# Streaming 96 columns in the gate products, the memories' keys and the memories' outputs of a two-layer tower

### Which function is being tuned?

```python
gates = softmax(x1 @ gate_w.T + gate_b)             # layer 0: 8 experts, w_gate0
probs = softmax(x @ w_gate)                         # layer 1: 4 memories, w_gate1
k = einsum('mbtd,mdk->mbtk', tx, w_k)               # keys, a 256x128 matrix per memory
# gated linear attention per memory and head; its outputs are A @ v, 64 columns a head
scores = softmax(xt @ Wr)                           # layer 1: 8 experts, w_r
```

### Which lines change?

Three gate products stream 96 columns of their pack from the gate's first column on (before: 8, 4 and 8), in place of the gate's own columns alone. The products of keys and of outputs, 64 columns each, stream up to 96, into the columns that the next product then writes; the last of a row stays at 64. The results that are read are unchanged. `w_r` moves inside its pack, so that enough columns follow it.

```diff
--- before.py
+++ after.py
@@ -72,6 +72,7 @@
 
 
 FILL_A = 96
+FILL_G = 96
 
 TILES = (2 * B * S + NE1 * 127) // 128
 FULL = -(-B * S // 128)
@@ -87,10 +88,9 @@
             ("ln1_w", E), ("ln1_b", E), ("ln2_w", E), ("ln2_b", E)],
     "l1": [("w_gate1", KC * MEM), ("w_g", KC * E), ("wq", KC * 128), ("wks", KC * 128), ("wvs", KC * E),
            ("wk", KC * MEM * 128), ("wv", KC * MEM * E), ("bgk", DECAYS), ("w_o", KC * E),
-           ("norm_w", E), ("upto", TOK), ("same", TOK), ("seq9", 1), ("iota64", SLOT),
+           ("norm_w", E), ("w_r", KC * NE1), ("upto", TOK), ("same", TOK), ("seq9", 1), ("iota64", SLOT),
            ("window_m", MCOLS), ("window_s", DALL - DM),
-           ("hsel", H1), ("bmask9", 3 * SEQS), ("bmask17", SEQS),
-           ("w_r", KC * NE1)],
+           ("hsel", H1), ("bmask9", 3 * SEQS), ("bmask17", SEQS)],
 }
 PACKS["route"] = [("turner", 128), ("tri", TOK), ("ones", TOK), ("eight", NE1), ("valid", GROUPS), ("step_g", NE1 * GROUPS), ("step_e", NE1),
                   ("fills", FULL), ("tile_no", TILES)]
@@ -401,6 +401,13 @@
 
             def chunks(x, tk, n=KC):
                 return [x[:tk, c * 128:(c + 1) * 128] for c in range(n)]
+
+            def gate_product(u, tk, w, n):
+
+                for c in range(KC):
+                    last = mm(PS[u][:tk, 0, 0:FILL_G], xT[u][:, c * TOK:c * TOK + tk],
+                              view(C[w], c * n, [1, FILL_G]), start=(c == 0), stop=(c == KC - 1))
+                return last
 
             def rows_product(u, tk, bank, w, n, lo=0):
 
@@ -515,7 +522,7 @@
                 yield
                 pe.wait_ge(landed["l0f"], 16)
                 pe.wait_ge(turn_copied["f"], nth(i, 2, TC, u))
-                rows_product(u, tk, 0, C["w_gate0"], NE0).then_inc(gate["f"], 1)
+                gate_product(u, tk, "w_gate0", NE0).then_inc(gate["f"], 1)
                 for j in range(4):
                     yield
                     if j == 3:
@@ -541,7 +548,7 @@
                 yield
                 pe.wait_ge(landed["l1"], 16)
                 pe.wait_ge(turn_copied["b"], nth(i, 0, TB, u))
-                rows_product(u, tk, 0, C["w_gate1"], MEM).then_inc(gate["b"], 1)
+                gate_product(u, tk, "w_gate1", MEM).then_inc(gate["b"], 1)
                 rows_product(u, tk, 1, C["w_g"], E).then_inc(g_prod, 1)
                 yield
                 pe.wait_ge(by_step, nth(i, 0, 1, u))
@@ -589,8 +596,9 @@
                     mm(PS[u][:, 1, 0:256], C["wq"][:, c * 128:(c + 1) * 128], xg[u][:, c * 256:(c + 1) * 256], start=(c == 0), stop=(c == KC - 1))
                 for m in range(MEM):
                     for c in range(KC):
-                        last = mm(PS[u][:, 1, 256 + m * SLOT:256 + (m + 1) * SLOT], C["wk"][:, (c * MEM + m) * 128:(c * MEM + m + 1) * 128],
-                                  xg[u][:, c * 256 + m * SLOT:c * 256 + (m + 1) * SLOT], start=(c == 0), stop=(c == KC - 1))
+                        n = min(FILL_G, (MEM - m) * SLOT)
+                        last = mm(PS[u][:, 1, 256 + m * SLOT:256 + m * SLOT + n], C["wk"][:, (c * MEM + m) * 128:(c * MEM + m + 1) * 128],
+                                  xg[u][:, c * 256 + m * SLOT:c * 256 + m * SLOT + n], start=(c == 0), stop=(c == KC - 1))
                 last.then_inc(qm_prod, 1)
                 yield
                 for m in range(MEM):
@@ -662,8 +670,9 @@
                 pe.wait_ge(qm_copied, nth(i, 1, 2, u))
                 for mp in range(PAIRM):
                     for hd in range(H1):
-                        last = mm(PS[u][:, 1, mp * E + hd * DV:mp * E + (hd + 1) * DV], AbM[u][:, (mp * H1 + hd) * 128:(mp * H1 + hd + 1) * 128],
-                                  vM[u][:, mp * E + hd * DV:mp * E + (hd + 1) * DV], start=True, stop=True)
+                        n = min(FILL_G, E - hd * DV)
+                        last = mm(PS[u][:, 1, mp * E + hd * DV:mp * E + hd * DV + n], AbM[u][:, (mp * H1 + hd) * 128:(mp * H1 + hd + 1) * 128],
+                                  vM[u][:, mp * E + hd * DV:mp * E + hd * DV + n], start=True, stop=True)
                 last.then_inc(om_prod, 1)
                 yield
                 pe.wait_ge(dexped, nth(i, 2, SB, u))
@@ -688,7 +697,7 @@
                 turn(u, tk, "b", chunks(xn[u], tk))
                 yield
                 pe.wait_ge(turn_copied["b"], nth(i, 2, TB, u))
-                rows_product(u, tk, 0, C["w_r"], NE1).then_inc(gate["b"], 1)
+                gate_product(u, tk, "w_r", NE1).then_inc(gate["b"], 1)
 
             def once():
                 pe.wait_ge(landed["gk"], 16)
```

### Where does the old version spend its time?

How to read it: one execution, slowest core, us unless ns; L and a number is a source line. 1 busy time by engine, 2 the same in 40 slices (tenths; PEclk the granted TensorE clock), 3 DMA queues, 4 the chain that set the end, 5 groups by cost and what they waited for, 6 DMA issues and landing times. The chain is left out here.

```text
span 995.1 us, 17079 instructions
## 1 busy us (share of the span) xinstructions
PE 846.9 (85%) x6160; PEld 591.1 (59%) x6161; DVE 528.3 (53%) x1543; ACT 368.5 (37%) x1014; POOL 187.0 (19%) x227
## 2 busy tenths in 40 slices
PE   5688989879889879889879999799675679999991
PEld 4557748648657657567567577465352346666660
DVE  1347475555675665664664665645535234444444
ACT  1324515315335144145145154142122335555550
POOL 2001312202203013012113022022130700000044
PEclk8789998998999989889989889887796889999996
DMA  9600000010000000000100000000545511111133
GB/s 372 243 16 2 2 6 2 1 37 1 2 6 2 20 18 1 6 1 1 36 2 2 6 2 1 5 2 6 206 175 165 201 45 46 42 42 53 42 103 119
DMA packets 25225, 50.75 MB, mean 51 GB/s; under 512 B 4678, under 2 KB 21164, under 8 KB 23612
## 3 DMA queue, kind: packets, MB, share of 16 engines
q1 hardware_dynamic: 19724, 39.39, 11.2%
q0 software_dynamic: 3840, 4.49, 1.7%
q10 hardware_dynamic: 1584, 5.83, 1.6%
HBM read 37.64 MB, written 12.03 MB: 50 GB/s over the span
## 5 line engine op out<-in xcount | busy, mean ns | idle before, releaser
L1358 PE MATMUL ps<-arena,xsT 128*128 (+1 forms) x264 | 126.7, 604 | 0.2 <-DVE xsT L1519 0.2
L408 PE MATMUL ps<-arena,xT 128*119 128x256 f32 (+4 forms) x360 | 96.2, 394 | 26.7 <-ACT xT L715 15.8
L891 POOL TENSOR_TENSOR rstd<-ve,roots 119x1 f32<-119x1 f32 (+1 forms) x60 | 34.6, 576 | 295.2 <-DVE ve L965 295.2
L408 PEld LDWEIGHTS ps<-arena,xT 128*119 128x119 f32 (+1 forms) x360 | 60.0, 208 | 50.4 <-ACT xT L715 16.3
L524 PE MATMUL ps<-arena,xT 128*119 128x512 f32 (+1 forms) x160 | 89.9, 702 | 0.0
L715 ACT ACTIVATE xT<-ps 128x238 f32<-128x238 f32 x70 | 25.9, 370 | 136.5 <-PE ps L399 136.5
L1358 PEld LDWEIGHTS ps<-arena,xsT 128*128 128x128 f32 x264 | 48.8, 195 | 36.1 <-issue 34.5
L1373 PE MATMUL ps<-arena,hmT 128*128 (+1 forms) x264 | 62.5, 379 | 0.7 <-ACT hmT L1440 0.7
L1373 PEld LDWEIGHTS ps<-arena,hmT 128*128 128x128 f32 x264 | 50.1, 190 | 21.6 <-issue 15.6
L1489 POOL DMA_INDIRECT token_rows<-expert_out,posu x20 | 22.6, 1130 | 163.2 <-DMA expert_out<-y 157.4
L1045 DVE TENSOR_REDUCE mxh<-ps 119x4 f32<-119x476 f32 (+1 forms) x80 | 43.9, 598 | 17.0 <-issue 9.1
(11 more groups left out here) (295 smaller groups left out, 1725.3 us busy)
## 6 DMA issues: line engine op xcount, KB each, us to landing
arena<-in_experts SPq DMA_DIRECT2D x6, 1536.0 KB, 14.7
arena<-in_experts ACTq DMA_DIRECT2D x3, 1536.0 KB, 15.9
arena<-in_l SPq DMA_DIRECT2D x1, 3882.0 KB, 27.6
arena<-in_patches SPq DMA_DIRECT2D x10, 357.0 KB, 3.2
expert_rows<-zeros SPq DMA_DIRECT2D x24, 128.0 KB, 4.7
xs<-expert_rows SPq DMA_DIRECT2D x24, 128.0 KB, 2.1
expert_out<-y SPq DMA_DIRECT2D x24, 128.0 KB, 1.7
arena<-in_l SPq DMA_DIRECT2D x1, 2789.0 KB, 13.0
```

Source lines behind the costliest of these rows:

```text
L408: last = mm(PS[u][:tk, bank, lo:lo + n], xT[u][:, c * TOK:c * TOK + tk], w[:, c * n:(c + 1) * n], start=(c == 0), stop=(c == KC - 1))
L891: G.tensor_tensor(rstd[u][:tk, :], ve[u][:tk, :], roots[:tk, 0:1], ALU.pow).then_inc(rstd_ready[half], 1)
L1358: last = mm(PS[u][:, 1 + p, :], xsT[u][:, c * 128:(c + 1) * 128], view(arena[:], e_at + (p * KC + c) * FF, [1, FF]), start=(c == 0), stop= ...
```

### How long did it take before?

| what | value |
|---|---|
| median of three runs | 1004.52 us (1001.69 to 1004.65) |
| the profiled execution | 996.94 us, its span 995.1 us |
| PE (TensorE) busy over the span | 846.9 us, 85% |
| PEld (weight loads) busy | 591.1 us, 59% |
| DVE, ACT, POOL busy | 53%, 37%, 19% |
| mean granted clock of TensorE | 0.908 of full speed |
| memories' outputs, 64 columns, mean of one, 150 to 690 us | 277 ns |
| gate of layer 1, 4 columns, mean of one, 150 to 690 us | 328 ns |
| PE waits, 150 to 690 us, longest sum | 18.1 us in 7 waits for DVE xn |

### What happened to the run time?

The edit saved 1.1% of the run time.

The kernel after took 993.17 us (median of four runs, 991.41 to 994.43), the kernel before 1004.59 us beside it (1001.69 to 1007.53): a ratio of 0.9885, with a 95% interval of 0.9852 to 0.9918. The change makes the kernel 1.15% faster, about 11.4 us. The forecast was 1005.5 us.

What follows compares the result with a forecast made beforehand. TensorE was taken to bound the loop; about 2 us for added columns and likely under 1 us of gate latency, with the clock falls staying, gave 1005.5 us, between 1000.0 and 1009.0 us.

Steps and rivals of the forecast that it cites:

- Where it acts: Loop over groups of seven sequences: TensorE sets the pace, so whatever lengthens keys and memories' outputs is paid in full.
- The cost of the added columns: Widened instructions: 0.2 us a group, about 2 us over ten; later gate ends at most 2 us more, likelier under 1.
- The clock: After TensorE's gaps: widened gates come once the clock has fallen, so falls to 1.2 GHz stay, give or take one or two.
- The price of a fall: Loop half turns: 70.40 us without a clock fall, 71.30 us with one, so a fall costs 0.9 us.
- strongest way to be wrong: Around TensorE's gaps: added columns keep the clock up, some six falls vanish, others recover earlier, 998 us; faster by over 0.3%: 0.22.

### Why was the prediction wrong?

The measured cause: the clock recovers earlier. TensorE's clock falls to 1.2 GHz after thin stretches (1.70 us busy of 3.50 ahead of one in the first trace of before), about where a gate product starts, and stays there for a while, called a low stretch here. Of the falls in eight traces, 36 came from 0.4 us before to 0.1 us after the start of the layer 0 gate product. The 16 with 8 columns in that product lasted 6.8 us, the 20 with 96 columns 3.4 us, without exception. With only the three gates widened the kernel took 990.75 us, with only the keys and outputs widened 1005.21 us, against 1004.64 us of the kernel before. With the layer 0 gate alone it took 995.09 us, and with the last gate alone 1005.93 us (1005.08 us before, beside it), no gain. Two settled half turns took 143.3 to 143.5 us in every kernel with 8 columns in the layer 0 gate and 140.0 us in every one with 96 (a half turn leads from one group of seven sequences to the next).

**Where it acts.** The prediction held that TensorE sets the pace in the loop. Right: PE was busy 15.3 us less than in a typical trace of before, 1006.21 us long, and the span fell by 14.8 us.

**The cost of the added columns, put at 2 us and some latency.** About right in its sum, not in its parts. The keys' and outputs' instructions cost nothing (sixteen keys take 1.73 us at either width, with weight loads busy throughout); with only these widened the ratio was 1.0029, with 1.0 inside its interval. The four instructions of a gate became 0.05 to 0.07 us longer at full clock (the last gate 0.49 us in place of 0.42) and about 0.1 us at half clock (the layer 0 gate 0.91 in place of 0.82), at most 3 us over thirty, part of it beside waits.

**The clock: "The widened gates come behind the gap, when the clock has already fallen ... so I expect these falls to stay".** This is the step that failed. The falls did stay: 18 between 76 and 692 us after, 16 and 19 in two traces before. But their length didn't, and the prediction counted falls without asking what ends one. That the gates run in the low stretch, taken as the reason why they couldn't help, is why the layer 0 gate does: its width there decided whether the stretch lasted 3.4 or 6.8 us. The trace of before already hinted at it. The stretch from 408.6 us, with the 8-column gate inside it, lasted 6.8 us, and the one from 480.2 us, where that gate had started 0.3 us ahead of the fall, 3.4 us.

This is also where "busy" misleads. In the first 3.4 us of the low stretch TensorE was busy for 3.29 us before, and the clock stayed low; it was busy for 3.15 us after, and the clock came back. An instruction of 8 columns took 268 ns and one of 64 columns 272 ns, so narrow products fill the busy row as well as wide ones do. The Trainium skill, "TensorE: Matmul & The Clock Gate", Part 1, says that the gate is set "based on how busy the PE has been recently". If "busy" is read as the busy row of the profile, these traces don't agree: the kernel with the lower busy row got its clock back first, and what differed was the width of the gate product. The sentence of the Trainium skill there, that the default state is throttled and that activity releases the throttle, does fit them: after, the granted clock is 1.00 again from 413.6 us on, behind 3.15 us of work.

**The price of a fall, 0.9 us.** Mis-sized, by a factor of about three. It was the difference of two neighbouring half turns, 70.40 us with one low stretch of 6.8 us and 71.30 us with two. But neighbouring half turns use different sets of buffers and aren't alike: with half of the low time taken off, an estimate from the second trace of before, they last 67.0 and 64.4 us by turns, and the 0.9 us are a fall of about 3.4 us less this 2.5 us. Two half turns of one kind in the same first trace, 66.90 us with 3.4 us at the low clock and 71.21 us with 13.7 us, give 4.3 us for 10.2 us, so some 3 us for a stretch of 6.8. Behind the front's gap, from the turn ahead of the gate to the same expert product, before took 14.6 us (407.73 to 422.35) and after 12.9 us (409.57 to 422.46): 3.4 us less at half clock are worth 1.7 us. Over two settled half turns before has low stretches of 6.8, 3.4, 6.8 and 6.8 us, after 3.4, 3.4, 3.4 and 6.8 us; the 6.8 us less are worth 3.4 us, and two half turns did take 143.3 and 139.95 us. Four and a half such pairs come to 15 us, against 13.9 us measured from first to tenth group between the second trace of before and after.

**The second fall.** Half of the gain of a settled pair of half turns is indirect. Before, the clock fell at every other start of the memories' gate 0.65 to 0.79 us ahead of that product (second trace), and stayed low for 6.8 us. With only the layer 0 gate widened, the memories' gate (still 4 columns) started 0.95 us ahead of that fall, and this stretch too shrank to 3.4 us. The move of 1.6 us is about what the shorter stretch at the layer 0 gate saves (1.7 us). That the one brings the other about is read from traces, not tested by itself.

**The baseline.** The prediction read mechanism and price from an execution of 996.94 us while the median was 1004.52 us, and didn't ask what it lacked. The kernel before falls into a pattern of 71.2 and 72.1 us a half turn; in that trace it did so only after four half turns. This is most of why the first traces of before and after differ by 5.5 us and the medians by 11.4 us.

**The other side.** An earlier recovery of the clock was named as a part of the strongest way to be wrong, beside some six falls that vanish, with 998 us. The recovery is what came, at nearly every gap ahead of the layer 0 gate, and it brought 993.17 us; the falls didn't vanish.

**What stays open.** More columns also make the product longer, at half clock by 0.09 us, and no run here separates the two. The kernel with only the memories' gate widened gained as much by its times (994.77 us) as the one with only the layer 0 gate (995.09 us). Its one trace, of 998.46 us, shows a stretch shortened by the width at a single fall, its settled pair of half turns is that of before (143.4 us), and one early half turn has no low stretch at all (65.3 us). So, as far as this trace shows, its gain lies in the turns before the loop settles, and whether the width or a mere shift of the work brings it is not shown; its quicker executions were not traced.

### What carries over to other kernels?

Read the granted clock behind each TensorE gap in fine windows, and ask for the length of each low stretch and for the work at its start: a narrow product there doubled it in this kernel, and streaming more columns cost little (nothing from 64 to 96, under 0.1 us per four instructions from 8 to 96). Weigh such a change where the falls are, not where the most instructions are; the keys and outputs, two thirds of the instructions widened here, did nothing. Price a fall from stretches of the same work: neighbouring turns of a loop with two sets of buffers can differ by more than the fall does. Where the profiled execution is well off the median, trace the kernel again before pricing anything from it.

### What did the hardware show that was not expected?

- Low stretches came in only a few lengths: of the 19 in the second trace of before 18 lasted 3.4 or 6.8 us (the last is cut off by the end of the stretch read). At the layer 0 gate with 8 columns a difference of some 0.2 us in the product's start decided which: 3.4 us when it started 0.24 us or more ahead of the fall, 6.8 us when it started at most 0.06 us ahead of it or up to 0.37 us behind.
- The loop falls in with the clock: its half turns settle into a fixed alternation (71.2 and 72.1 us before, 71.7 and 68.2 us after). Two executions of one kernel, alike once settled, differ by 9.3 us in span (995.1 and 1004.4), 7.0 us of it in the first four half turns, before the shorter one settles.
